# Scores over the full height of the array with zero-padded queries, and a gate product made while the hidden layer is read

## The chip, the core and the metric

One Trainium2 chip, one of its cores. The metric is device microseconds of one execution, a median over runs; lower is better. TensorE (PE, with its weight loads as PEld), VectorE (DVE), ScalarE (ACT), GpSimd (POOL) and SyncE (SP, which issues the DMAs) run side by side. Each takes its own instructions in order and waits on semaphores that others raise.

## What is computed

Two sequences of 1024 tokens with 128 features pass through half a transformer stack, one global attention, and the same half stack again. A half stack has six layers, each a local attention and a gated hidden layer (cut to what matters):

```python
def attn_layer(x, Wqkv, qs, ksc, Wo):        # 16 heads of 64, windows of 32 tokens
    q, k, v = heads(split(x @ Wqkv, 3))
    q = rotary(l2norm(q) * qs);  k = rotary(l2norm(k) * ksc)
    # each window's queries see their own window and the one before
    sim = einsum('bhwie,bhwje->bhwij', q, k_two_windows) * 8.0
    out = einsum('bhwij,bhwje->bhwie', softmax(masked(sim)), v_two_windows)
    return merge(out) @ Wo

def ffn_layer(x, g, bln, W1, b1, W2, b2):
    hg = layernorm(x, g, bln) @ W1 + b1      # 2 x 341 columns
    a, gate = split(hg, 2)
    return (a * gelu(gate)) @ W2 + b2

for i in range(6):
    x = attn_layer(shift_tokens(x), ...) + x
    x = ffn_layer(shift_tokens(x), ...) + x
```

## The kernel before

The 2048 tokens are 16 tiles of 128. The unit of work is a **slot**: one tile and one group of four heads. A layer has 64 slots, a half stack 384, both halves 768. Every engine runs the same loop `for m in range(FIRST, END): slot(h, m)`, written out by hand: in its slot m an engine does step A for slot m, step B for slot m - LAG_B, and so on, so the order of an engine's queue is the order of lines in its `slot`. Nothing is planned by a scheduler; semaphores alone tie the engines together.

TensorE's slot: three projections of q and k into QK2 (L495 to L497, two banks in turn), small transposes and down products in the spare part of a bank and the transposes of the probabilities (L508 to L528), the four transposes of rotated q and k (L537, into TPS_, one bank), the mask as a product (L584), the scores of the group's first half of heads (L573), probabilities times values (L603, "AV"), in some slots a product of the hidden layer (L622 to L624) or of WVO (L555), the values (L635, "V", into VPS, one bank), and last the scores of the second half (L573 again).

The four heads of a group lie as two pairs (`pr`); in a pair one head takes feature rows 0 to 63 of QT and KT and the other 64 to 127 (`hh`). A score product takes 64 rows, 32 queries and 64 keys. The two halves use different rows and add to the same bank of S2, and `scores_half` keeps them apart: the second starts only when the first has landed. Products in f32 are two records each, so a half is 16 records, in four column tiles of 32.

ScalarE's slot: V out of VPS (L714), QT and KT out of TPS_ (L719, L720), four exponentials (L727), squares (L735), then per four slots a logarithm and an exponential for the norms and the split of x (L745), per block the steps of the layer norm and gelu (L762), which needs a table load before and after it (L762, L763).

Four tiles make a **block** of 16 slots. Its hidden layer is 512 columns in three chunks, each with a linear and a gate part: six products in slots 45 to 50 of the block, each read by VectorE with its bias into LS or GS (L909); gelu over all of GS in slot 51; GpSimd multiplies GS and LS into HT, tile by tile (L435, slots 52 to 55); down products follow in slots 55, 59, 63 and 67. They are placed in a bank of QK2 between two projections: a product waits for the rotary products that VectorE makes out of that bank (L865 to L867, which wait for the squares of L735), and the next projection waits for VectorE's read.

WVO is the product of the value and output weights, one group in each of four slots of a layer, made in two halves around V (L555), read by VectorE (L914, L916).

Of the kernel before, what the change touches and what calls it, by code (L numbers as in the profile page):

```python
# [15 lines left out]
P = 128  # L16
# [24 lines left out]
LAG_ADD, LAG_RN, LAG_KN, LAG_T, LAG_QK, LAG_S, LAG_EXP, LAG_SUM, LAG_PR, LAG_PT, LAG_AV = 2, 5, 6, 8, 9, 10, 11, 12, 13, 14, 15  # L41
LAG_V, LAG_VR = 11, 12
# [38 lines left out]
def xn_item(m):  # L81

    for i in range(CT):
        b = block_at(m, XNT_AT + 2 * i)
        if b is not None:
            return b, i
# [9 lines left out]
def up_item(m):  # L96

    for k in range(6):
        b = block_at(m, UP_AT + k)
        if b is not None:  # L100
            return b, k // 2, 1 - k % 2
# [27 lines left out]
SEG, FILL = running(has_segment), running(has_fill)  # L129

# [11 lines left out]
def build(nc, x, wq, wk, wv, wqkv, wvt, qk_rows, qk_swap_rows, wo, ln_g, ln_b, w1, b1, w2,  # L142
          rope_cos, rope_sin, ident, masks, out):
    with ExitStack() as ctx:
# [50 lines left out]
        QT = sb("QT", [P, 4, 2, P])  # L195
# [16 lines left out]
        LS = sb("LS", [P, 3, CT * P])  # L212
        HT = sb("HT", [P, 3, CT * P])
# [10 lines left out]
        WA, WAT = [flat(t, 0, 3 * P).rearrange("p (a b) -> p a b", a=3) for t in (GS, LS)]  # L224
# [18 lines left out]
        wvo_half = sem("wvo_half"); scores_half = sem("scores_half"); wvo_ready = sem("wvo_ready"); tab_ready = sem("tab_ready")  # L243
# [13 lines left out]
        gelu_ready = sem("gelu_ready"); h_ready = sem("h_ready"); x_new = sem("x_new")  # L257
# [11 lines left out]
        N_SET = 6  # L269

        @block.sync
        def _(sp):
# [71 lines left out]
            for h in range(2):  # L344
# [9 lines left out]
                if h == 0:  # L354
                    sp.wait_ge(h_ready, HTILES)
# [7 lines left out]
        def _(pool):  # L363
            pool.memset(XSA[:, :, :], 0.0).then_inc(const_set, 1)
            pool.memset(KT[:, :, :], 0.0).then_inc(const_set, 1)
            pool.memset(ONE[:, :], 1.0).then_inc(const_set, 1)
# [23 lines left out]
            def slot(h, m):  # L390
# [36 lines left out]
                for i in range(CT):  # L427
                    b = block_at(m, GATE_AT + i)
                    if b is not None:
                        B = h * HBLOCKS + b  # L430
                        pool.wait_ge(gelu_ready, B + 1)
                        if B >= 1:
                            pool.wait_ge(x_new, CT * (B - 1) + i + 1)
                        cols = slice(i * P, (i + 1) * P)
# [268 lines left out]
        def _(act):  # L703
# [4 lines left out]
            def slot(h, m):  # L708
# [22 lines left out]
                if slot_active(n):  # L731
                    act.wait_ge(qk_done, N(n) + 1)
                    if n >= 2:
                        act.wait_ge(summed, N(n) - 1)
# [359 lines left out]
```

## Time and profile before

| | |
|---|---|
| median of 3 runs | 4003.78 us (3992.22 to 4009.86) |
| profiled execution | 4001.63 us, span of the trace 3999.6 us |
| mean granted TensorE clock | 0.957 |
| TensorE busy | 3726.4 us (93%) |
| VectorE busy | 2944.1 us (74%) |
| ScalarE busy | 2836.1 us (71%) |
| GpSimd busy | 2562.8 us (64%) |

A busy share is an average over the span: two half stacks with the global attention between them. An engine that is busy 93% may still work at half its clock or with loads in the open. The start times in the rows count from the start of the span.

### The profile page before, as it was taken

To read this page: it belongs to the slowest core of one execution; us is meant where nothing else is said; L and a number is where in the kernel's file an instruction comes from. 1 tells how busy PE (TensorE), PEld (TensorE's weight loads), DVE (VectorE), ACT (ScalarE), POOL (GpSimd) and SP (SyncE) were. 2 spreads that over 40 slices of the span, in tenths; PEclk is the share of its full clock that TensorE was granted. 3 is DMA by queue.
4 is the path that set the end of the run, shared out by engine and by line. 5 is a ranking of instruction groups with operands and counts; after the bars stand their busy time and mean duration, and the time that the engine had idled before them with its cause. 6 is when DMAs were issued, how large, how long until landed. Compare 5 with 4: busy or idle time off the path is not lost.

```text
span 3999.6 us, 175835 instructions
## 1 busy us (share of the span) xinstructions
PE 3726.4 (93%) x72227; PEld 2840.1 (71%) x72227; DVE 2944.1 (74%) x8367; ACT 2836.1 (71%) x10178; POOL 2562.8 (64%) x3274
## 2 busy tenths in 40 slices
PE   6999999999999999999669999999999999999997
PEld 4777777777777777777447777777777777777775
DVE  6877777777777777775457877777777777777773
ACT  3877776776777777776227777777777777777774
POOL 5766775775676676675106766766766765766663
PEclk8999999999999999999789999999999999999997
DMA  2001001001000100100001001001001001000000
GB/s 80 15 14 26 15 10 29 18 10 29 18 10 19 26 13 19 25 12 7 3 6 36 9 17 28 13 16 28 12 15 27 15 15 26 15 15 9 11 8 15
DMA packets 167546, 73.30 MB, mean 18 GB/s; under 512 B 117720, under 2 KB 164320, under 8 KB 166752
## 3 DMA queue, kind: packets, MB, share of 16 engines
q1 hardware_dynamic: 166752, 62.07, 6.3%
q8 instruction: 578, 9.47, 1.0%
q14 instruction: 216, 1.77, 0.2%
HBM read 35.81 MB, written 1.05 MB: 9 GB/s over the span
## 4 chain that ended last, share of the span: by engine, by line
PE 83%; ACT 9%; issue 3%; DVE 3%; POOL 1%; DMA 0%; SPq 0%; DVEq 0%; POOLq 0%
PE b_v L635 18%; PE b_s L573 12%; PE b_out L603 11%; PE b_t L537 9%; PE b_qk L495 7%; PE b_qk L496 4%; PE b_qk L497 4%; PE b_pt L528 4%; PE b_qk L622 3%; PE b_pt L523 3%; PE b_s L584 2%; ACT GS L762 2%; PE b_qk L555 2%; ACT PR L727 2%; PE b_qk L624 2%
## 5 line engine op out<-in xcount | busy, mean ns | idle before, releaser
L727 ACT ACTIVATE PR<-b_s,BIAS,RN 128x64 f32<-128x64 f32 x3072 | 1209.1, 412 | 66.5 <-DVE BIAS L849 63.5
L714 ACT ACTIVATE VR<-b_v 128x512 f32<-128x512 f32 x768 | 458.5, 597 | 836.6 <-PE b_v L635 835.9
L405 POOL TENSOR_TENSOR PR<-PR,RSUM 128x256 f32<-128x256 f32 x768 | 472.1, 615 | 887.6 <-DVE RSUM L923 887.6
L411 POOL TENSOR_TENSOR QKR<-QKC,QKS 128x512 f32<-128x512 f32 x768 | 983.8, 1281 | 16.5 <-DVE QKS L867 12.9
L635 PE MATMUL b_v<-WVO,XTF 128*32 128x128 f32 x24576 | 854.6, 281 | 0.0
L635 PEld LDWEIGHTS b_v<-WVO,XTF 128*32 128x32 f32 x24576 | 690.9, 113 | 106.5 <-issue 97.2
L845 DVE TENSOR_REDUCE b_s<-b_s 128x4 f32<-128x256 f32 x768 | 330.6, 430 | 559.3 <-PE b_s L573 556.0
L573 PE MATMUL b_s<-KT,QT 64*32 64x64 f32 x24576 | 669.9, 225 | 0.0
L727 ACT ACTIVATION_READ_ACCUMULATOR PR<-b_s,BIAS,RN 128x1 f32 x3072 | 648.1, 211 | 0.0
L573 PEld LDWEIGHTS b_s<-KT,QT 64*32 64x32 f32 x24576 | 417.2, 108 | 321.1 <-issue 315.8
L537 PE MATMUL b_t<-IDF,QKR 128*128 128x128 f32 x3072 | 478.6, 279 | 123.3 <-ACT KT L720 123.3
L865 DVE TENSOR_TENSOR QKC<-b_qk,TABC 128x512 f32<-128x512 f32 x768 | 531.0, 691 | 13.2 <-ACT SQ L735 10.2
L896 DVE TENSOR_REDUCE SS<-SQ 128x8 f32<-128x512 f32 x768 | 518.6, 675 | 0.0
L603 PE MATMUL b_out<-VR,PT 128*32 128x128 f32 x12096 | 510.6, 285 | 0.0
L735 ACT ACTIVATE SQ<-b_qk 128x512 f32<-128x512 f32 x768 | 470.5, 613 | 35.9 <-PE b_qk L497 35.8
L418 POOL TENSOR_TENSOR QKR<-QKR,RN 128x256 f32<-128x256 f32 x768 | 471.6, 614 | 0.0
L537 PEld LDWEIGHTS b_t<-IDF,QKR 128*128 128x128 f32 x3072 | 346.6, 143 | 159.2 <-POOL QKR L418 119.7
L495 PE MATMUL b_qk<-WQH,XTH 128*128 128x512 f32 x768 | 392.6, 511 | 44.7 <-DVE GRS L916 31.2
L603 PEld LDWEIGHTS b_out<-VR,PT 128*32 128x32 f32 x12096 | 296.3, 111 | 74.7 <-issue 7.0
L422 POOL TENSOR_TENSOR XTL<-XTF,XTH 128x128 fp32r<-128x128 f32 x192 | 87.7, 457 | 377.2 <-ACT XTH L745 377.2
L887 DVE COPY PT<-b_pt 128x256 f32<-128x256 f32 x768 | 317.9, 414 | 0.9 <-PE b_pt L528 0.9
L867 DVE TENSOR_TENSOR QKS<-b_qk,TABS 128x256 f32<-128x256 f32 x768 | 318.3, 414 | 0.0
(141 smaller groups left out, 6287.7 us busy)
## 6 DMA issues: line engine op xcount, KB each, us to landing
WQR<-wqkv SPq DMA_DIRECT2D x48, 256.0 KB, 3.1
XSA<-X SPq DMA_DIRECT2D x384, 32.0 KB
XSA<-X SPq DMA_DIRECT2D x384, 31.8 KB
WVT<-wvt SPq DMA_DIRECT2D x12, 512.0 KB, 4.5
WO<-wo SPq DMA_DIRECT2D x12, 512.0 KB, 5.7
XSA<-X SPq DMA_DIRECT2D x336, 0.2 KB
W<-w SPq DMA_DIRECT2D x12, 341.0 KB, 3.5
W<-w SPq DMA_DIRECT2D x12, 128.0 KB
```

The source lines that it names most:

```text
L405: pool.tensor_tensor(pr, pr, RSUM[:, s % 4, :].unsqueeze(1).unsqueeze(3).to_broadcast([P, 2, GH, WIN]), ALU.mult).then_inc(probs_ready, 1)
L411: pool.tensor_tensor(QKR[:, n % QKR_RING, :], QKC[:, n % 2, :], QKS[:, n % 2, :], ALU.add).then_inc(rot_added, 1)
L418: pool.tensor_tensor(kk, kk, RN[:, T % 4, g, GH:].unsqueeze(2).to_broadcast([P, GH, DH]), ALU.mult).then_inc(rot_ready, 1)
L495: mm(QK2[:, n % 2, :], XTH[:, T % 2, :], WQH[:, q % WQ_RING, :], start=True, stop=False)
L537: last = tr(TPS_[:, i * P:(i + 1) * P], QKR[:, s % QKR_RING, i * P:(i + 1) * P], IDF[:, :])
L573: last = mm(S2[rows, s % 2, i * KEYS:(i + 1) * KEYS], QT[dims, s % 4, pr, rows], keys, start=False, stop=True, skip_group_check=True)
L603: last = mm(OUTP[rows, 0:P], PT[:, s % 2, blk, rows], VR[:, vt, g, vw * P:(vw + 1) * P], start=(g == 0 and blk == 0), stop=(g == GROUPS - ...
L635: last = mm(VPS[i * WIN:(i + 1) * WIN, w * P:(w + 1) * P], XTF[:, T % XTF_RING, w * WIN:(w + 1) * WIN], WVO[:, i, g, :], start=True, stop= ...
L727: e = A(PR[:, s % 4, :, i, :], S2[:, s % 2, i * KEYS:(i + 1) * KEYS].rearrange("p (a b) -> p a b", a=2), ACT.Exp, bias=BIAS[:, s % 2, i:i ...
L735: A(SQ[:, n % 2, :], QK2[:, n % 2, :], ACT.Square).then_inc(squared, 1)
L865: dve.tensor_tensor(qc, raw, tab(TABC, 0, DH), ALU.mult)
L896: dve.tensor_reduce(SS[:, T % 2, g, :], SQ[:, n % 2, :].rearrange("p (h d) -> p h d", d=DH), AX.X, ALU.add).then_inc(summed, 1)
```

## The change

Scores: QT gets a second copy of each pair of queries. The tile is cleared once; ScalarE writes the first head's rows into copy 0 and the second head's rows into copy 1, so that in each copy the other head's rows stay zero. Every score product then takes all 128 rows of QT and KT, and both halves run one after the other ahead of AV; `scores_half` and the second stretch behind V go. QT and KT are copied out in the slot of their transposes instead of the next, which shortens the lags from the scores on by one.

Hidden layer: the three gate products come first (slots 47, 48, 49), gelu in slot 50, the three linear ones in slots 52, 53, 54. VectorE reads each linear product with its bias added and multiplied by GS, straight into HT, which gets two buffers. LS and GpSimd's product go. The down products move to slots 58, 62, 66, 70. On ScalarE the slot of gelu evacuates the next slot's V ahead of gelu, and in the slot after it QT and KT come first.

```diff
-LAG_ADD, LAG_RN, LAG_KN, LAG_T, LAG_QK, LAG_S, LAG_EXP, LAG_SUM, LAG_PR, LAG_PT, LAG_AV = 2, 5, 6, 8, 9, 10, 11, 12, 13, 14, 15
-LAG_V, LAG_VR = 11, 12
+LAG_ADD, LAG_RN, LAG_KN, LAG_T, LAG_S, LAG_EXP, LAG_SUM, LAG_PR, LAG_PT, LAG_AV = 2, 5, 6, 8, 9, 10, 11, 12, 13, 14
+LAG_V, LAG_VR = 10, 11
...
-STATS_AT, RSTD_AT, NEWTON_AT, XN_AT, XNT_AT, XNH_AT, XNL_AT = 20, 33, 34, 35, 36, 43, 44
-UP_AT, GELU_AT, GATE_AT, DOWN_AT = 45, 51, 52, 55
-WVO_AT, WVLOAD_AT, TAB_AT, W1_AT, ROWS_AT = 9, 14, 37, 37, 6
+STATS_AT, RSTD_AT, NEWTON_AT, XN_AT, XNH_AT, XNL_AT = 21, 34, 35, 36, 45, 46
+XNT_AT, UP_AT, GELU_AT, DOWN_AT = (39, 40, 43, 44), (47, 48, 49, 52, 53, 54), 50, 58
+WVO_AT, WVLOAD_AT, TAB_AT, W1_AT, ROWS_AT = 8, 13, 37, 40, 6
...
-FIRST, END = -4, SLOTS + 54
+FIRST, END = -4, SLOTS + 56
...
-            return b, k // 2, 1 - k % 2
+            return b, k % 3, 1 - k // 3
...
+def fills(B, k):
+    return FILL[B // HBLOCKS, BLOCK * (B % HBLOCKS) + UP_AT[k]]
...
-        QT = sb("QT", [P, 4, 2, P])
+        QT = sb("QT", [P, 4, 2, 2, P])
...
-        LS = sb("LS", [P, 3, CT * P])
-        HT = sb("HT", [P, 3, CT * P])
+        HT = sb("HT", [P, 2, 3, CT * P])
...
+            pool.memset(QT[:, :, :, :, :], 0.0).then_inc(const_set, 1)
...
-                        pool.tensor_tensor(HT[:, :, cols], GS[:, :, cols], LS[:, :, cols], ALU.mult).then_inc(h_ready, 1)
...
-                        pe.wait_ge(h_ready, CT * B + i + 1)
+                        pe.wait_ge(fill_read, fills(B, 5))
...
-                    scores(s, 0).then_inc(scores_half, 1)
+                    for hh in range(2):
+                        for pr in range(2):
+                            for w in range(WINS):
...
+                                last = mm(S2[rows, s % 2, i * KEYS:(i + 1) * KEYS], QT[:, s % 4, hh, pr, rows], keys,
+                                          start=False, stop=True, skip_group_check=True)
+                    last.then_inc(scores_done, 1)
...
-                s = m - LAG_S
-                if slot_active(s):
-                    pe.wait_ge(scores_half, N(s) + 1)
-                    scores(s, 1).then_inc(scores_done, 1)
...
+                def queries_keys(m):
+                    s = m - LAG_T
...
+                        for hh in range(2):
+                            dims = slice(DH * hh, DH * hh + DH)
+                            A(QT[dims, s % 4, hh, :, :], TPS_[dims, 0:2 * P].rearrange("p (a b) -> p a b", a=2), ACT.Copy)
...
+                held, holds = block_at(m - 1, GELU_AT) is not None, block_at(m, GELU_AT) is not None
+                if held:
+                    queries_keys(m)
+                    exponentials()
+                    squares()
+                else:
+                    values(m)
+                    exponentials()
+                    queries_keys(m)
+                    squares()
+                if holds:
+                    values(m + 1)
...
-                    act.wait_ge(fill_read, FILL[h, BLOCK * b + UP_AT + 5])
+                    act.wait_ge(fill_read, fills(h * HBLOCKS + b, 2))
...
-                    dve.tensor_scalar((LS, GS)[part][:, k, :], QK2[:, (m + 1) % 2, :], B1[:, k, l, part:part + 1], None, ALU.add).then_inc(fill_read, 1)
+                    made, bias = QK2[:, (m + 1) % 2, :], B1[:, k, l, part:part + 1]
+                    if part:
+                        dve.tensor_scalar(GS[:, k, :], made, bias, None, ALU.add).then_inc(fill_read, 1)
+                    else:
+                        B = h * HBLOCKS + b
+                        dve.wait_ge(gelu_ready, B + 1)
+                        dve.scalar_tensor_tensor(HT[:, B % 2, k, :], made, bias, GS[:, k, :], ALU.add, ALU.mult).then_inc(fill_read, 1)
```

## Rows read from the trace of the kernel before

**Rows 1.** The page, part 4: the chain that ended last, by engine.
```profile
...
PE 83%; ACT 9%; issue 3%; DVE 3%; POOL 1%; DMA 0%; SPq 0%; DVEq 0%; POOLq 0%
...
```

**Rows 2.** The waits of TensorE: waited for, us in total, times, longest us.
```profile
...
PE b_t L537 <- ACT KT L720: 123.3, 56, 3.4
...
PE b_qk L495 <- DVE GRS L916: 31.2, 48, 1.0
...
```

**Rows 3.** TensorE in order of time, one plain slot: start us, us, instruction.
```profile
...
945.35 0.50 PE L495 MATMUL b_qk<-WQH,XTH 128*128 128x512 f32 x1
...
946.47 0.60 PE L537 MATMUL b_t<-IDF,QKR 128*128 128x128 f32 x4
...
947.11 0.43 PE L573 MATMUL b_s<-KT,QT 64*32 64x64 f32 x16
947.47 0.64 PE L603 MATMUL b_out<-VR,PT 128*32 128x128 f32 x16
947.93 1.06 PE L635 MATMUL b_v<-WVO,XTF 128*32 128x128 f32 x32
948.92 0.43 PE L573 MATMUL b_s<-KT,QT 64*32 64x64 f32 x16
949.27 0.50 PE L495 MATMUL b_qk<-WQH,XTH 128*128 128x512 f32 x1
```

**Rows 4.** TensorE in order of time, in the slot behind a gelu.
```profile
...
937.04 0.63 PE L537 MATMUL b_t<-IDF,QKR 128*128 128x128 f32 x4 [2.57 <-ACT KT L720]
937.50 0.27 PE L584 MATMUL b_s<-MASK,IDB 128*128 128x256 bf16 x1
...
```

**Rows 5.** ScalarE in order of time, around the same gelu.
```profile
...
931.65 1.28 ACT L762 ACT_TABLE_LOAD   x1
...
935.74 0.60 ACT L714 ACTIVATE VR<-b_v 128x512 f32<-128x512 f32 x1
936.24 0.38 ACT L719 ACTIVATE QT<-b_t 128x256 f32<-128x256 f32 x1
...
936.76 0.42 ACT L727 ACTIVATE PR<-b_s,BIAS,RN 128x64 f32<-128x64 f32 x1
...
938.29 0.63 ACT L735 ACTIVATE SQ<-b_qk 128x512 f32<-128x512 f32 x1
```

**Rows 6.** Windows over that slot and the next: stretch, us, busy by engine, PEclk.
```profile
...
933.17:945.35 12.18, 9.61 (x188) 7.58 (x182) 8.04 (x21) 9.58 (x29) 8.81 (x12) 0.86 0.03 6
...
```

**Rows 7.** Windows within a stretch of scores, L573 alone; x counts those in flight.
```profile
...
1009.40:1009.46 0.06, 0.06 (x8) 0.06 (x12) 1.00 0.00 0
1009.46:1009.52 0.06, 0.06 (x12) 0.06 (x14) 1.00 0.00 0
...
```

**Rows 8.** Windows within a block of V, L635 alone.
```profile
...
952.52:952.63 0.11, 0.11 (x8) 0.11 (x8) 1.00 0.21 42
952.63:952.74 0.11, 0.11 (x12) 0.11 (x8) 1.00 0.23 47
...
```

**Rows 9.** Lines L573, then L635: weight loads, ns min/median/max.
```profile
...
L573 PEld LDWEIGHTS b_s<-KT,QT x24576: 102/107/174, 54.3 to 3938.6; 64*32 64x32 f32 x200
...
L635 PEld LDWEIGHTS b_v<-WVO,XTF x24576: 106/110/178, 61.1 to 3940.4; 128*32 128x32 f32 x200
...
```

**Rows 10.** VectorE in order of time: hidden-layer read, then rotary products.
```profile
...
927.41 0.75 DVE L909 TENSOR_SCALAR LS<-b_qk,B 128x512 f32<-128x512 f32 x1 [0.71 <-PE b_qk L624]
...
929.36 0.69 DVE L865 TENSOR_TENSOR QKC<-b_qk,TABC 128x512 f32<-128x512 f32 x1
...
930.30 0.41 DVE L867 TENSOR_TENSOR QKS<-b_qk,TABS 128x256 f32<-128x256 f32 x1
...
```

**Rows 11.** Groups by line and form: the split of x on ScalarE.
```profile
...
L745 ACT ACTIVATE XTH<-XTF 128x128 fp32r<-128x128 f32 x192 | 63.9, 333 | 17.8 <-DVE XTF L873 17.8
...
```

**Rows 12.** The chain, window 1838 to 1946 us: shares by line.
```profile
...
by line: issue 29.5%; PE b_v L635 11.4%; PE b_pt L523 8.4%; PE b_out L603 6.2%; PE b_s L573 5.2%; PE b_t L537 4.8%; POOL HT L435 4.5%; ACT VR L714 3.9%; POOL XN L399 2.4%; POOL XNL L426 2.3%; PE b_qk L622 2.0%; DVE ST L817 1.9%; ACT KT L720
...
```

**Rows 13.** GpSimd in order of time, at the start.
```profile
...
0.73 1.80 POOL L364 MEMSET XSA<- 128x2048 f32 x1 [0.29 <-POOLq L1088]
...
```

More of the change, by code:

```diff
@@ L223, in build @@
         MRAW = flat(GS, 0, 3 * GH * KEYS).rearrange("p (a b) -> p a b", a=3)
-        WA, WAT = [flat(t, 0, 3 * P).rearrange("p (a b) -> p a b", a=3) for t in (GS, LS)]
+        WA, WAT = [flat(t, 0, 3 * P).rearrange("p (a b) -> p a b", a=3) for t in (GS, HT)]
         GX, GXT = [flat(t, 0, SEQ).rearrange("p (a b) -> p a b", a=TPS) for t in (QKC, QKS)]
@@ L268, in build @@
         block = ctx.enter_context(nc.Block())
-        N_SET = 6
+        N_SET = 7
         @block.sync
@@ L454, in slot @@
                             if L >= 1:
-                                pool.wait_ge(gelu_ready, h * HBLOCKS + CT * l)
+                                pool.wait_ge(fill_done, fills(L * CT - 1, 5))
                             pool.tensor_tensor(hi, raw, ONE[:, 0:1].to_broadcast([P, HID]), ALU.mult).then_inc(w1_ready, 1)
@@ L522, in slot @@
                         for k, (lo, r) in enumerate(HCH):
-                            last = mm(MISC, HT[0:r, k, i * P:(i + 1) * P], W2[0:r, L % 2, k, :], start=(k == 0), stop=(k == 2))
+                            last = mm(MISC, HT[0:r, B % 2, k, i * P:(i + 1) * P], W2[0:r, L % 2, k, :], start=(k == 0), stop=(k == 2))
                     s = m - LAG_PT
@@ L556, in joined @@
                     return last
-                def scores(s, hh):
+                s = m - LAG_S
+                if slot_active(s):
                     T, g = s // GROUPS, s % GROUPS
@@ L561, in scores @@
                     base = (t % 2) * P
-                    dims = slice(DH * hh, DH * hh + DH)
-                    for pr in range(2):
-                        for w in range(WINS):
-                            rows = slice(w * WIN, (w + 1) * WIN)
-                            keys = KT[dims, g * 2 + pr, :]
-                            if w or t % 2:
-                                keys = keys[:, base + (w - 1) * WIN:base + (w + 1) * WIN]
-                            else:
-                                other = 2 * P // WIN if t % TPS == 0 else 2 * P // WIN - 1
-                                keys = keys.rearrange("p (a b) -> p a b", b=WIN)[:, 0:other + 1:other, :]
-                            i = 2 * hh + pr
-                            last = mm(S2[rows, s % 2, i * KEYS:(i + 1) * KEYS], QT[dims, s % 4, pr, rows], keys,
-                                      start=False, stop=True, skip_group_check=True)
-                    return last
-                s = m - LAG_S
-                if slot_active(s):
-                    t = (s // GROUPS) % TILES
                     kind = 1 if t % 2 else 2 if t % TPS == 0 else 0
@@ L721, in slot @@
-                s = m - LAG_EXP
-                if slot_active(s):
-                    T, g = s // GROUPS, s % GROUPS
-                    act.wait_ge(bias_ready, N(s) + 1)
-                    for i in range(GH):
-                        hh, pr = i // 2, i % 2
-                        e = A(PR[:, s % 4, :, i, :], S2[:, s % 2, i * KEYS:(i + 1) * KEYS].rearrange("p (a b) -> p a b", a=2), ACT.Exp, bias=BIAS[:, s % 2, i:i + 1],
-                              scale=RN[:, T % 4, g, 2 * pr + hh:2 * pr + hh + 1], accum_out=SUM[:, s % 4, i:i + 1])
-                    e.then_inc(exp_done, 1)
@@ new lines, in exponentials @@
+                def exponentials():
+                    s = m - LAG_EXP
+                    if slot_active(s):
+                        T, g = s // GROUPS, s % GROUPS
+                        act.wait_ge(bias_ready, N(s) + 1)
+                        for i in range(GH):
+                            hh, pr = i // 2, i % 2
+                            e = A(PR[:, s % 4, :, i, :], S2[:, s % 2, i * KEYS:(i + 1) * KEYS].rearrange("p (a b) -> p a b", a=2), ACT.Exp, bias=BIAS[:, s % 2, i:i + 1],
+                                  scale=RN[:, T % 4, g, 2 * pr + hh:2 * pr + hh + 1], accum_out=SUM[:, s % 4, i:i + 1])
+                        e.then_inc(exp_done, 1)
```

59 lines of the change are left out of this document (28 added, 31 removed).

## The prediction

> **What bounds the kernel now.** I read the page's chain of work that ended last first: TensorE carries most of it and ScalarE comes next [rows 1]. So the work of TensorE's queue and the places where it stands still decide. The waits view names the two places where it stands longest in the layers: the transposes of L537, held by ScalarE's copy into KT, and the first projection of a slot, held by VectorE after a WVO product [rows 2]. Then I went through one plain slot in order of time [rows 3]. The reader is to see there that TensorE is never idle, that the slot takes 3.92 us (945.35 to 949.27), and that the scores take two stretches of it, 947.11 to 947.47 and 948.92 to 949.27. Last I read the slot after a gelu, where the transposes wait 2.57 us [rows 4], and ScalarE's queue beside it: table load, gelu, table load, then the copies that TensorE waits for [rows 5]. That slot and the next take 12.18 us together where two plain ones take 7.84, with a mean granted clock of 0.86 [rows 6]: one gelu costs 12.18 - 7.84 = 4.34 us, of which 2.57 is idleness and 1.77 work at the lower of the two clock levels, 1.2 GHz, to which the clock fell after the idleness.
>
> **Part 1, the scores.** Sixteen products (32 records) per slot stay, with 64 columns and 32-column tiles; the contraction goes from 64 rows to 128 and the second half moves up to the first. Within a stretch, four more records are in flight every 0.06 us [rows 7], a round of the four tiles; the exact step that fits 0.36 us is 0.08 for the first and 0.056 for each later round, with about 0.11 for draining into another tile form. The two stretches cost 0.36 + 0.35 = 0.71 now [rows 3]. The new one has eight rounds, 0.08 + 7 x 0.056 = 0.47, and no drain behind it, since the AV products that follow have the same 128*32 form; they also save some 0.02 on their own first round. Per slot: -0.71 + 0.47 - 0.02 = -0.26 us. The drain into the projections at the slot's end remains, then behind V instead of behind scores.
>
> The unknown is the round with 128 rows. From below it cannot beat the 64-row round of 0.056, since the columns stay. From above the nearest row is V's round, 128*32 with 128 columns, 0.11 us [rows 8]. I take 0.056: V has twice the columns and twice the round, so nothing in V's round is left over for its weight load, and a weight load lasts 107 ns with 64 rows and 110 with 128 [rows 9]. On this point the Trainium skill speaks against the change: "TensorE: Matmul & The Clock Gate", Part 3, says that a weight load overlaps running matmuls only where the row group differs, and here every record would use all row groups. By that rule a round would carry its load in the open, which is rival D below; the trace disagrees so far, because V's eight loads per 0.11 us run under its own matmuls.
>
> This holds where TensorE is the bound. Of 768 slots, 48 hold a WVO product and then wait 31.2 / 48 = 0.65 us for VectorE [rows 2]; there the second stretch lay ahead of that wait, so its removal is given back and the slot only gains the longer first stretch, -0.36 + 0.47 - 0.02 = +0.09. Sum: 720 x -0.26 + 48 x 0.09 = **-183 us**.
>
> What must keep pace: in a slot with a hidden-layer product, VectorE reads the bank in 0.75 us [rows 10] while V takes 0.99 [rows 3], and the next projection waits for that read. The second scores stretch covered it too; without it some 0.1 us of cover is left. The new evacuation, an addition and product with GS, is not in the trace: between 0.69 (a two-tensor operation of the same size out of PSUM) and 0.75 [rows 10]; either fits, and whatever exceeds the cover costs its excess on 144 + 144 slots. It also waits for the gelu, which by the sum below is long done. ScalarE's copy of the queries becomes two copies of 64 partitions with the same 256 columns; 0.26 us each (936.24 to 936.76 holds QT and KT [rows 5]), so ScalarE gains 0.26 per slot; that a half-height copy is cheaper I don't assume. Its slot then has 0.50 + 3 x 0.26 + 1.53 + 0.5 = 3.3 us of work against 3.66 of TensorE: it fits, with little over.
>
> **Part 2, gelu.** Three gate products now come ahead of gelu (slots 47 to 49 of a block), gelu in slot 50, the linear ones in 52 to 54. Count from the start of TensorE's slot 51. ScalarE first evacuates V of slot 50 (waiting some 0.1 for its end, then 0.50), then the split of x and the two small RSTD steps that fall in this slot, three operations below 0.33 each [rows 11], 0.8 in all overlapped; then the table loads and gelu, 931.65 to 935.74 = 4.09 [rows 5], to 5.5. Then come the copies of slot 51 (3 x 0.26) and, by the 0.28 from the first exponential (936.76) to the transposes (937.04) [rows 4, 5], transposes at 6.5; the four exponentials take 1.53 (936.76 to 938.29) and let the mask of slot 52 go at 7.95; the square of slot 51 is over at 8.4. TensorE needs 3.66 for slot 51 and 1.0 to the transposes of slot 52: due at 4.65, so it waits 1.85. The mask is due 0.46 later (937.04 to 937.50 [rows 4]), 6.96, and waits 1.0, because slot 51's exponentials now stand behind gelu; before, they stood ahead of it. The linear product behind AV is due 0.20 + 0.47 + 0.55 later, 9.2, and needs slot 51's rotary products, which VectorE starts when the square is over and which take 929.36 to 930.71 = 1.35 [rows 10]: 9.8, a wait of 0.6. The reader should see the shape: one idle stretch of 2.57 becomes three, 1.85 + 1.0 + 0.6 = 3.5. Nothing reason gives me keeps the clock up: I expect it to fall as now, and to cost 1.77 less the 0.6 that slower work fills of the last wait, up to all of it: 1.1 to 1.8. One gelu then costs 4.6 to 5.3 us, I take 4.9, against 4.34: +0.56 x 46 (48 gelus, the last of each half lies in the drain) = **+26 us**. The bounds are 2 us (only the first wait, full clock) and 6.4 (clock low twice as long).
>
> **Part 3, what goes with it.** The gate products on GpSimd leave (four per block); GpSimd isn't on the chain except in the drain of each half, where they hold 4.5% of 108 us, 4.9 us [rows 12]. The linear evacuations after gelu give some back: -4 per half, **-8 us**, between -16 and +4 for both. HT gets two buffers, so the product no longer waits for the block before. One more clearing, of QT, like XSA's 1.80 us once [rows 13]: left at 0, at most 2. The lags shortened by one slot, the down products moved by three: the DMAs that shift new rows keep their three slots to the next layer, some 11 us. SyncE's queue waits for the same events as before but for the one load between the halves.
>
> **The sum.** The profiled execution took 4001.6 us around its span of 3999.6; 4001.6 - 183 + 26 - 8 = 3837. The median of the runs, 4003.8, lies 0.05% above the profiled one, so 3839 as a median.
>
> **Rivals.** *B, the gelu wait is healed:* the work ahead of gelu is done sooner, TensorE's waits stay short or split enough that the clock holds. One gelu costs 2 to 3.5: 46 x (2.75 - 4.34) = -73 in place of +26: 3740. For it: the idleness is split; against: it is longer in sum. *C, gelu goes deeper:* ScalarE, 0.26 fuller per slot, has not caught up when the next wait comes, or the clock stays low twice as long: 6.4 per gelu, +95: 3906. For it: 3.3 of 3.66; against: four slots per block hold down products and six hold hidden products, in which ScalarE has 0.6 to 1 us to spare. *D, slower:* the weight load of a 128-row tile does not hide, so a round of the scores takes V's 0.11: the stretch is 0.08 + 7 x 0.11 = 0.85, the slot -0.71 + 0.85 - 0.02 = +0.12 and a WVO slot +0.47, in sum +109; 4001.6 + 109 + 26 - 8 = 4129. It decides from a round of about 0.09 us on. Against it stand [rows 8, 9]. *E, nothing moves:* VectorE or ScalarE turns out to set the slot at what it is now, so that TensorE only waits more; the two had idle time in the plain slot, so little speaks for it: 3995 to 4010.
>
> **Chances.** Forecast 0.61, B 0.17, C 0.13, D 0.06, E 0.03. A measurement here tells about 0.5% from no change, 20 us. Faster: the first three but for a remainder, 0.90; same 0.03; slower 0.07. The forecast's own spread (gelu 4.3 to 5.6, drain, evacuation cover) is 3810 to 3870; with most of B and C the range is 3735 to 3910, which leaves out D, E and the far end of B.
>
> **What will show it.** Right for part 1: one stretch of scores of about 0.47 before AV, none after V, plain slots near 3.66 without idleness. For part 2: idleness at three lines in slot 52, on the transposes (behind KT), on the mask (behind the exponentials) and on the first linear product (behind the rotary products), and a clock that falls behind them once per block. Wrong would be: idleness of TensorE in the plain slots (then an engine beside it sets the pace), rounds of more than 0.06, a first projection that waits for the hidden layer's read, or a single short wait after gelu.

## The result, and the profile after

The changed kernel takes 3819.0 us against 4002.5 us, medians of four runs each, a ratio of 0.9541 with the interval [0.9518, 0.9565]: 183 us faster, 20 us below the 3839 forecast. The profiled execution takes 3820.6 us with a span of 3818.7.

The page of the kernel after: span, busy time by engine (part 1), the chain by engine (part 4, as [rows 1]), and two groups of part 5.

```profile
span 3818.7 us, 176374 instructions
...
PE 3510.5 (92%) x72227; PEld 2768.8 (73%) x72227; DVE 2883.6 (76%) x8367; ACT 3184.0 (83%) x10946; POOL 2383.1 (62%) x3083
...
PE 77%; ACT 12%; DVE 4%; issue 3%; POOL 3%; DMA 0%; SPq 0%; POOLq 0%; DVEq 0%
...
L626 PEld LDWEIGHTS b_v<-WVO,XTF 128*32 128x32 f32 x24576 | 682.0, 112 | 113.7 <-issue 105.4
...
L574 PEld LDWEIGHTS b_s<-KT,QT 128*32 128x32 f32 x24576 | 390.9, 112 | 161.8 <-issue 159.6
...
```

TensorE gave back 216 us of busy time and the kernel 183. ScalarE went from 71% busy to 83%, and its share of the chain from 9% to 12%. The weight loads of the scores (L574), now of 128 rows, last as long as V's (L626).

TensorE in order of time after: a plain slot, the slot behind a gelu, and the start of the next (as [rows 3] and [rows 4]).

```profile
886.54 0.50 PE L491 MATMUL b_qk<-WQH,XTH 128*128 128x512 f32 x1
...
887.55 0.60 PE L533 MATMUL b_t<-IDF,QKR 128*128 128x128 f32 x4
...
888.19 0.65 PE L574 MATMUL b_s<-KT,QT 128*32 128x64 f32 x32
888.66 0.62 PE L594 MATMUL b_out<-VR,PT 128*32 128x128 f32 x16
889.10 1.06 PE L626 MATMUL b_v<-WVO,XTF 128*32 128x128 f32 x32
890.08 0.51 PE L491 MATMUL b_qk<-WQH,XTH 128*128 128x512 f32 x1
...
893.32 0.63 PE L533 MATMUL b_t<-IDF,QKR 128*128 128x128 f32 x4 [2.05 <-ACT KT L712]
894.86 0.37 PE L563 MATMUL b_s<-MASK,IDB 128*128 128x256 bf16 x1 [0.92 <-ACT PR L721]
895.17 1.08 PE L574 MATMUL b_s<-KT,QT 128*32 128x64 f32 x32
896.02 1.08 PE L594 MATMUL b_out<-VR,PT 128*32 128x128 f32 x16
897.03 0.80 PE L613 MATMUL b_qk<-XNH,W1H 128*128 128x512 f32 x1
...
898.61 1.94 PE L626 MATMUL b_v<-WVO,XTF 128*32 128x128 f32 x32
900.47 0.62 PE L491 MATMUL b_qk<-WQH,XTH 128*128 128x512 f32 x1
...
```

The plain slot takes 3.54 us (886.54 to 890.08). It holds no small transposes; with them, as the one of [rows 3], a slot takes 3.66 where that took 3.92. Its scores are one stretch of 0.47 (888.19 to 888.66), nothing stands between V and the next projection, and TensorE is never idle. The slot behind the gelu takes 10.39. Its transposes wait 2.05 and its mask 0.92; from there on everything takes about twice as long, the scores 0.85 instead of 0.47, V 1.86 instead of 0.98. Windows over the two slots show the same by the granted clock (the last three columns are PEclk, DMA share and GB/s, as [rows 6]). The third line is the slot behind another gelu, and below it its first linear product:

```profile
...
890.08:900.47 10.39, 7.42 (x97) 4.94 (x93) 5.18 (x15) 8.60 (x27) 6.66 (x10) 0.68 0.03 7
900.47:905.29 4.82, 4.82 (x98) 3.62 (x95) 3.01 (x9) 4.00 (x15) 1.60 (x2) 0.97 0.02 7
...
819.64:828.11 8.47, 5.01 (x97) 3.40 (x93) 4.28 (x13) 8.39 (x27) 5.83 (x8) 1.00 0.01 3
```

```profile
826.21 0.50 PE L613 MATMUL b_qk<-XNH,W1H 128*128 128x512 f32 x1 [0.49 <-DVE QKS L876]
```

There the transposes and the mask wait the same 2.05 and 0.92, but the clock stays at 1.00, and the slot takes 8.47. (1.00 is the higher of the clock's two levels, 2.4 GHz; 0.68 is a mean over the slot of that and the lower, 1.2 GHz.) So it is behind 7 of the 42 gelus that have projections behind them; behind the other 35 the granted clock falls, and the slot takes 8.7 to 10.9. The mean of the 42 is 9.7, and the same slot with a hidden-layer product and no gelu ahead of it takes 4.6.

The waits after (engine, line, releaser: us in total, times, longest us; as [rows 2]):

```profile
...
PE b_t L533 <- ACT KT L712: 95.2, 48, 3.2
PE b_qk L491 <- DVE GRS L931: 48.0, 48, 1.0
...
PE b_s L563 <- ACT PR L721: 34.3, 44, 0.9
...
PEld b_qk L613 <- DVE QKS L876: 21.9, 48, 0.9
```

Both waits of [rows 2] are still there, the first 28 us shorter and the second 17 longer, and two others have come beside them: behind a gelu TensorE now waits for the copies (95.2 / 48 = 1.98 on average) and then for the exponentials (34.3 / 44 = 0.78). The wait for the rotary products is one of the weight load (21.9 / 48 = 0.46); the products themselves stand idle for the full 0.49 only where the clock stays up (the slot at 819.64), and in the slot at 890.08 not at all, since the slower AV products last as long. Each WVO slot waits 1.0 for VectorE, where it waited 0.65.

ScalarE around the same gelu (as [rows 5]):

```profile
887.92 1.28 ACT L771 ACT_TABLE_LOAD   x1
...
890.71 1.28 ACT L772 ACT_TABLE_LOAD   x1
892.01 0.77 ACT L711 ACTIVATE QT<-b_t 64x256 f32<-64x256 f32 x2
892.79 0.39 ACT L712 ACTIVATE KT<-b_t 128x256 f32<-128x256 f32 x1
893.07 0.40 ACT L721 ACTIVATE PR<-b_s,BIAS,RN 128x64 f32<-128x64 f32 x1
...
894.60 0.61 ACT L731 ACTIVATE SQ<-b_qk 128x512 f32<-128x512 f32 x1
...
```

From the first copy to the first exponential it is 1.06 (892.01 to 893.07), where the two copies before took 0.52 [rows 5].

**Where the time went.** Between the first and the last projection of each half the kernel gained 81 and 78 us; the way from the last projection of a half to the next half's first, or to the end, became 11.6 shorter each time; the start costs 1.1 more: 181, the difference of the two spans. A block without WVO takes about 71.6 instead of 75.5, one with it 81.6 instead of 83.8 (medians).

### The profile page after: what moved, and what is told of

Read it like the earlier page. It is cut to its first block, busy times and chain, and to the rows that moved or that the text cites. A ratio compares the mean times of both kernels' runs of the same rounds, so it can differ in the third digit from the quotient of the medians.

```text
span 3818.7 us, 176374 instructions
## 1 busy us (share of the span) xinstructions
PE 3510.5 (92%) x72227; PEld 2768.8 (73%) x72227; DVE 2883.6 (76%) x8367; ACT 3184.0 (83%) x10946; POOL 2383.1 (62%) x3083
## 4 chain that ended last, share of the span: by engine, by line
PE 77%; ACT 12%; DVE 4%; issue 3%; POOL 3%; DMA 0%; SPq 0%; POOLq 0%; DVEq 0%
PE b_v L626 16%; PE b_s L574 10%; PE b_out L594 8%; PE b_t L533 7%; PE b_qk L491 7%; PE b_qk L492 4%; PE b_qk L493 4%; PE b_pt L524 4%; PE b_qk L613 3%; PE b_pt L519 3%; ACT PR L721 3%; PE b_s L563 2%; PE b_qk L614 2%; PE b_qk L615 2%; ACT GS L771 2%
## 5 line engine op out<-in xcount | busy, mean ns | idle before, releaser
L626 PE MATMUL b_v<-WVO,XTF 128*32 128x128 f32 x24576 | 845.8, 278 | 0.0
L626 PEld LDWEIGHTS b_v<-WVO,XTF 128*32 128x32 f32 x24576 | 682.0, 112 | 113.7 <-issue 105.4
L711 ACT ACTIVATE QT<-b_t 64x256 f32<-64x256 f32 x1536 | 582.8, 379 | 24.1 <-PE b_t L533 14.6
L533 PE MATMUL b_t<-IDF,QKR 128*128 128x128 f32 x3072 | 472.2, 277 | 96.4 <-ACT KT L712 95.2
L574 PE MATMUL b_s<-KT,QT 128*32 128x64 f32 x24576 | 517.9, 226 | 0.0
L574 PEld LDWEIGHTS b_s<-KT,QT 128*32 128x32 f32 x24576 | 390.9, 112 | 161.8 <-issue 159.6
L594 PE MATMUL b_out<-VR,PT 128*32 128x128 f32 x12096 | 492.1, 279 | 0.5 <-DVE PT L896 0.5
L731 ACT ACTIVATE SQ<-b_qk 128x512 f32<-128x512 f32 x768 | 455.6, 593 | 27.1 <-PE b_qk L493 27.1
L533 PEld LDWEIGHTS b_t<-IDF,QKR 128*128 128x128 f32 x3072 | 361.9, 143 | 114.8 <-issue 110.9
L594 PEld LDWEIGHTS b_out<-VR,PT 128*32 128x32 f32 x12096 | 320.1, 113 | 3.5 <-issue 1.3
```

Source lines behind the costliest of these rows:

```text
L533: last = tr(TPS_[:, i * P:(i + 1) * P], QKR[:, s % QKR_RING, i * P:(i + 1) * P], IDF[:, :])
L574: last = mm(S2[rows, s % 2, i * KEYS:(i + 1) * KEYS], QT[:, s % 4, hh, pr, rows], keys, start=False, stop=True, skip_group_check=True)
L594: last = mm(OUTP[rows, 0:P], PT[:, s % 2, blk, rows], VR[:, vt, g, vw * P:(vw + 1) * P], start=(g == 0 and blk == 0), stop=(g == GROUPS - ...
L626: last = mm(VPS[i * WIN:(i + 1) * WIN, w * P:(w + 1) * P], XTF[:, T % XTF_RING, w * WIN:(w + 1) * WIN], WVO[:, i, g, :], start=True, stop= ...
L711: A(QT[dims, s % 4, hh, :, :], TPS_[dims, 0:2 * P].rearrange("p (a b) -> p a b", a=2), ACT.Copy)
```

## The experiments

The theory to test was the prediction's own: the scores' form carries the gain, the early copies are worth nothing, the gelu's new order costs a little. The rival: ScalarE's queue decides, and a change gains by what stands in it ahead of a gelu and behind it. Ratios are to the kernel before on the same chip; "one gelu" is a slot behind a gelu and the next, less two such slots without. The kernel before took 4002.5 us beside the change, 4000.2 beside runs 1 to 4, 3997.8 beside runs 5, 6, 8 and 9, and 3993.3 beside runs 7 and 10 to 12, so a difference of times between these groups is uncertain by up to 9 us.

**1 to 3. The scores and the copies, each without the rest.** The kernel before with padded queries and both score halves ahead of AV, the copies out of TPS_ left a slot behind their transposes:

```diff
...
-                            keys = KT[dims, g * 2 + pr, :]
+                            keys = KT[:, g * 2 + pr, :]
...
-                    scores(s, 0).then_inc(scores_half, 1)
+                    scores(s, 0)
+                    scores(s, 1).then_inc(scores_done, 1)
...
-                    A(QT[:, s % 4, :, :], TPS_[:, 0:2 * P].rearrange("p (a b) -> p a b", a=2), ACT.Copy)
+                    for hh in range(2):
+                        dims = slice(DH * hh, DH * hh + DH)
+                        A(QT[dims, s % 4, hh, :, :], TPS_[dims, 0:2 * P].rearrange("p (a b) -> p a b", a=2), ACT.Copy)
```

> The kernel before with the padded queries and both halves of the scores ahead of AV, all else as before: the copies of QT and KT still come in the slot after their transposes, behind V's evacuation, and the hidden layer is untouched. Theory A (the gain is the scores' form and place, the copies' slot is a side matter): 4002 - 183, some 3820 us. Theory B (the copies had to move): V's end to the next transposes is evacuation 0.5, three copies 0.78 and 0.28 more, 1.6 us with some start, and no stretch of scores lies behind V any more, so the transposes due at 1.0 us wait 0.4 to 0.6 in nearly every slot: 720 x (0.35 to 0.6) = 250 to 430 on top of 3820, so 4070 to 4250 us, slower than before.

4344.9 us, ratio 1.0863 [1.0836, 1.0889]: 345 slower, beyond even the 4250 that the rival allowed. TensorE's waits, two plain slots of TensorE, and ScalarE in the first of them:

```profile
PE b_t L538 <- ACT KT L718: 526.9, 558, 4.2
```

```profile
1025.98 0.51 PE L496 MATMUL b_qk<-WQH,XTH 128*128 128x512 f32 x1
...
1027.91 0.63 PE L538 MATMUL b_t<-IDF,QKR 128*128 128x128 f32 x4 [0.63 <-ACT KT L718]
...
1030.47 0.51 PE L496 MATMUL b_qk<-WQH,XTH 128*128 128x512 f32 x1
```

```profile
1026.12 0.60 ACT L710 ACTIVATE VR<-b_v 128x512 f32<-128x512 f32 x1 [0.43 <-PE b_v L636]
1026.61 0.75 ACT L717 ACTIVATE QT<-b_t 64x256 f32<-64x256 f32 x2
1027.38 0.38 ACT L718 ACTIVATE KT<-b_t 128x256 f32<-128x256 f32 x1
1027.66 0.40 ACT L725 ACTIVATE PR<-b_s,BIAS,RN 128x64 f32<-128x64 f32 x1
```

The two engines wait for each other in a ring: V ends (1025.98), ScalarE evacuates it, copies QT twice and KT, and only then are the next transposes let go (1027.91), because TPS_ is one bank. From V's end to the transposes it is 1.93; the transposes, mask, scores, AV and V behind them take 2.56 to 1030.47; together 4.49 in place of 3.92. The second stretch of scores behind V had covered 0.35 of that ring, and the copies were 0.53 shorter.

The same with the copies in the slot of their transposes, behind the exponentials:

```diff
...
-LAG_ADD, LAG_RN, LAG_KN, LAG_T, LAG_QK, LAG_S, LAG_EXP, LAG_SUM, LAG_PR, LAG_PT, LAG_AV = 2, 5, 6, 8, 9, 10, 11, 12, 13, 14, 15
+LAG_ADD, LAG_RN, LAG_KN, LAG_T, LAG_S, LAG_EXP, LAG_SUM, LAG_PR, LAG_PT, LAG_AV = 2, 5, 6, 8, 10, 11, 12, 13, 14, 15
...
-                s = m - LAG_QK
...
+                s = m - LAG_T
+                if slot_active(s):
+                    T, g = s // GROUPS, s % GROUPS
+                    act.wait_ge(rotT_done, N(s) + 1)
```

> The same with the copies moved into the slot of their transposes, behind the exponentials; the hidden layer, gelu (end of slot 51) and GpSimd's product as before. Theory A: 3820 us, as the changed kernel without its gelu cost and its shorter drain, each about 20 us. Theory B adds that behind gelu TensorE then waits for V's evacuation and not for the copies: 1.5 to 2 us per gelu instead of 4.3, so 46 x -2.3 = -106 on top: about 3715 us, faster than the changed kernel.

3800.5 us, 0.9503 [0.9483, 0.9522]: 15 us by the ratios and 19 by the times below the whole change, whose interval it just overlaps, 544 us away from run 1 by this one move, and between the two figures expected. That move alone, the same edit on the kernel before with nothing else:

> The kernel before with nothing but the copies of QT and KT moved into the slot of their transposes; scores with 64 rows in two stretches. Theory A: no change to speak of, 3990 to 4005 us, since the plain slots do not wait for the copies. Theory B: the transposes behind gelu no longer wait 2.57 us; V waits about 0.6 instead, the clock stays up, and 46 x (0.6 to 1 in place of 4.34) = -155 to -170: 3830 to 3850 us.

3837.4 us, 0.9594 [0.9578, 0.961]. It is worth 163 us, as the rival had it. In the slot behind a gelu and the next, by windows (columns as above), then ScalarE's queue around that gelu:

```profile
891.60:896.73 5.13, 4.14 (x98) 3.10 (x92) 4.89 (x12) 5.09 (x13) 4.93 (x7) 1.00 0.05 12
896.73:900.66 3.93, 3.93 (x98) 3.16 (x92) 3.24 (x10) 3.93 (x17) 3.27 (x5) 1.00 0.02 4
```

```profile
889.45 0.39 ACT L728 ACTIVATE QT<-b_t 128x256 f32<-128x256 f32 x1
889.71 0.40 ACT L729 ACTIVATE KT<-b_t 128x256 f32<-128x256 f32 x1
...
890.62 1.28 ACT L762 ACT_TABLE_LOAD   x1
...
894.71 0.60 ACT L714 ACTIVATE VR<-b_v 128x512 f32<-128x512 f32 x1
```

The copies now stand ahead of the gelu. TensorE runs on through transposes, mask, scores and AV, and the first thing that it needs from behind the gelu is V's bank: 46.8 us over 44 waits, 1.06 each. The clock stays up, here and behind 41 of the 42 gelus. One gelu costs 5.13 + 3.93 - 2 x 3.93 = 1.2 here, where it cost 4.3 [rows 6].

**4. The hidden layer's part.** The kernel after with the scores put back to two halves of 64 rows around V, one copy of the queries:

```diff
...
-                        for hh in range(2):
-                            dims = slice(DH * hh, DH * hh + DH)
-                            A(QT[dims, s % 4, hh, :, :], TPS_[dims, 0:2 * P].rearrange("p (a b) -> p a b", a=2), ACT.Copy)
+                        A(QT[:, s % 4, :, :], TPS_[:, 0:2 * P].rearrange("p (a b) -> p a b", a=2), ACT.Copy)
...
+                s = m - LAG_S
+                if slot_active(s):
+                    pe.wait_ge(scores_half, N(s) + 1)
+                    scores(s, 1).then_inc(scores_done, 1)
```

> The changed kernel with the scores put back: 64 rows, one copy of the queries, the second half behind V. What stays is the new order of the hidden layer and gelu, the product in the evacuation, and the copies' earlier slot. Theory A: part 1 undone, 3819 + 183 = about 4000 us. Theory B (the gelu order costs what the copies' slot would give): also near 4000, but by 46 x 4.9 us of gelu, to be seen as the same three waits (transposes, mask, first linear product) in the slot behind gelu.

3955.2 us, 0.9889 [0.9871, 0.9907], where both theories had about 4000. So the scores' form is worth 136 us within the change (3955.2 - 3819.0; 139 by the ratios). Against run 3, which also has the early copies, the new hidden layer with its order around gelu costs 118. TensorE's waits show what it undid:

```profile
PE b_t L532 <- ACT KT L718: 42.8, 44, 2.2
PE b_s L579 <- ACT PR L727: 40.5, 44, 0.9
```

In the slot of gelu the next V goes ahead of it and the copies of the slot after it come first behind it: what TensorE needs soonest is again behind the 4 us of table loads and gelu.

**5. The form or the place of the scores.** Run 2, but with the second half of the scores, in 128 rows, left behind V (against the kernel before, in TensorE's queue):

```diff
...
-                    scores(s, 0).then_inc(scores_half, 1)
+                    scores(s, 0)
...
                 s = m - LAG_S
                 if slot_active(s):
-                    pe.wait_ge(scores_half, N(s) + 1)
                     scores(s, 1).then_inc(scores_done, 1)
```

> The kernel before with early copies and padded queries, but the second half of the scores still behind V, without the wait for the first half. Theory A (the gain of a plain slot lies in the tile form, since two drains go, not in the place): plain slots of 3.66 as with both halves ahead of AV, and the same sum as that run, 3800 us. Theory B (the place matters: the stretch behind V gives ScalarE 0.35 us of lead for V's evacuation): the waits behind gelu are shorter than with both halves ahead, by up to 0.35 in each of two slots: 3765 to 3800 us. Theory C (the form is worth nothing, the shorter sum of stretches was): 3837 us as with early copies alone.

3798.8 us, 0.95 [0.9481, 0.9518], the same as run 2. The stretch ahead of AV:

```profile
946.66 0.43 PE L573 MATMUL b_s<-KT,QT 128*32 128x64 f32 x16
946.90 0.62 PE L603 MATMUL b_out<-VR,PT 128*32 128x128 f32 x14
```

It takes 0.24 for the 16 records that took 0.36 in 64 rows [rows 3]. What is gained is the one form, 128*32, from the scores to V, and not that the stretch moved.

**6 and 7. Gelu elsewhere.** The kernel after with gelu in slot 51 at the end of ScalarE's slot, behind its copies and squares, V's evacuation first in every slot, the down products three slots earlier and the steps of the norm one:

```diff
...
-XNT_AT, UP_AT, GELU_AT, DOWN_AT = (39, 40, 43, 44), (47, 48, 49, 52, 53, 54), 50, 58
+XNT_AT, UP_AT, GELU_AT, DOWN_AT = (38, 40, 42, 44), (47, 48, 49, 52, 53, 54), 51, 55
...
+                values(m)
                 if held:
                     queries_keys(m)
                     exponentials()
-                    squares()
                 else:
-                    values(m)
                     exponentials()
                     queries_keys(m)
-                    squares()
-                if holds:
-                    values(m + 1)
+                squares()
```

> The changed kernel with gelu in slot 51 and at the end of ScalarE's work of that slot (values, exponentials, copies, squares, then gelu), so that slot 52's transposes, mask and first linear product find slot 51's work done; down products in slots 55, 59, 63, 67, so that slot 51 holds one; the layer norm's small steps one slot earlier, so that slot 51 holds none of them. In the slot after, copies come ahead of exponentials. Theory A (the three waits are made by the order on ScalarE, and go with it): V of slot 52 waits for its evacuation 1.0 and the first linear product some 0.3, 1.3 per gelu in place of 4.97, the clock stays up: 3819 - 46 x 3.6 = about 3655 us. Theory B (ScalarE's sum of work binds, whatever the order): it takes 2 to 3 per gelu as in the run with early copies: 3690 to 3725 us.

3687.1 us, 0.9222 [0.9208, 0.9236]: 132 below the change, just under the rival's 3690 to 3725. At each gelu one wait of run 3's size is left, V's products for V's bank, 46.5 us over 44, 1.06 each; in 18 of the slots after, the first projection also waits 0.9 for VectorE's product into HT (15.8 us). The same kernel with 64-row scores, by the edit of run 4:

> The kernel of e5 with the scores put back: 64 rows, one copy of the queries, second half behind V. It asks what part 1 is worth where gelu's waits are small. Theory A (0.26 to 0.27 us of TensorE in each slot, as summed): 720 x 0.27 less what WVO slots give back, 183 to 190, so 3870 us. Theory B (with TensorE that much shorter ScalarE takes over, so the scores give only what they gave on top of early copies, 37 us): 3725 us.

3803.1 us, 0.9521 [0.9502, 0.954], between the 3725 and the 3870 expected. The form of the scores is worth 116 us in this order (120 by the ratios), and 37 between runs 3 and 2. The reason is in ScalarE's queue: with 64 rows V waits 12.4 us over 44, with 128 rows 46.5. A shorter slot of TensorE and longer copies both leave ScalarE later behind a gelu.

The cost of one gelu can be put side by side, by the starts of the first projection in each trace (means over the 42 gelus with projections behind them, as the slots differ from block to block):

| kernel | slot + next | without gelu | one gelu |
|---|---|---|---|
| before | 8.23 + 4.11 | 3.93 + 3.93 | 4.5 |
| after | 9.66 + 4.75 | 4.60 + 4.70 | 5.1 |
| 3, early copies alone | 5.16 + 3.97 | 3.93 + 3.93 | 1.3 |
| 2, with the scores | 6.06 + 4.55 | 3.66 + 3.66 | 3.3 |
| 4, after with 64 rows | 8.71 + 5.10 | 4.85 + 4.96 | 4.0 |
| 6, gelu in slot 51 | 6.07 + 5.11 | 4.60 + 4.70 | 1.9 |
| 7, the same with 64 rows | 5.38 + 4.95 | 4.86 + 4.96 | 0.5 |

With 44 such gelus (the wait of the mask comes 44 times) it explains the different prices of the scores: -183 + 44 x (5.1 - 4.0) = -135 where 136 was measured, and -183 + 44 x (1.9 - 0.5) = -121 where 116 was. It also gives the 118 between runs 3 and 4: 44 x (4.0 - 1.3) = 119. For runs 3 and 2 it gives -183 + 44 x (3.3 - 1.3) = -95 where 37 was measured. Of the rest, some 28 lie in the fifth and sixth slot after the one behind the gelu, in blocks without WVO: 4.14 and 3.95 on average in place of 3.66. There, in about half of these blocks, the first projection waits for VectorE's rotary products (0.4 to 0.7, once 2.1) and the next transposes another 0.2 to 0.3. In the whole run that first wait is:

```profile
PE b_qk L496 <- DVE QKS L865: 22.2, 33, 2.2
```

What holds the remaining 30 was not taken apart.

**8 and 9. Gelu without its tables.** A square in place of gelu and neither table load, in the kernel before and after:

```diff
...
-                    A(gs, gs, ACT.Gelu).then_inc(gelu_ready, 1)
-                    act.preload_act_table_set(TABLES)
+                    A(gs, gs, ACT.Square).then_inc(gelu_ready, 1)
```

> The kernel before with a square in place of gelu and no table loads: it leaves gelu out. ScalarE is free 2.57 us earlier, just the wait of the transposes, and the clock need not fall: 48 x -4.34 = -208, some 3795 us. If something else waited behind it, less.

> The changed kernel with a square in place of gelu and no table loads: it leaves gelu out. All three waits of the slot behind gelu (1.85, 1.0, 0.6) fall below zero when ScalarE is 2.57 us earlier: 48 x -4.97 = -239, some 3580 us. The difference of the two runs' gains is what the new order costs: about 30 us. If ScalarE's sum of work bound the block, much less than 239 would come back.

3867.2 us, 0.9669 [0.965, 0.9689], and 3648.1 us, 0.9121 [0.9103, 0.914]: 131 and 171 us, where 208 and 239 were expected. A wait of the first, then two of the second:

```profile
PE b_t L537 <- ACT KT L720: 46.9, 67, 1.1
```

```profile
PE b_qk L613 <- DVE QKS L875: 22.0, 44, 0.7
PE b_s L563 <- ACT PR L721: 16.0, 44, 0.9
```

In the kernel before, the slot behind the gelu falls to 3.96 on average, which gives 180 us; but some 60 come back in later slots, more than half of them two slots on, where the transposes now wait for the KT copy. In the kernel after, 2.57 us of table loads are gone from a chain in which the waits stand one behind the other (2.05, 0.92 and 0.49 at full clock), so a remainder stays: the mask and the first linear product still wait, and the slot takes 6.0 on average instead of 4.6. The second expectation had treated the three waits as if all ended together.

**10. Idleness and the clock.** The kernel after with 24 small products into an unused part of the bank, ahead of the transposes in the slot behind gelu, where TensorE would be idle:

```diff
...
+                    if block_at(m - 2, GELU_AT) is not None and slot_active(m):
+                        for _ in range(24):
+                            last = mm(PTB[:, 3 * P:4 * P], IDB[:, :], MASK[:, 0, 0:P], start=True, stop=True, skip_group_check=True)
```

> The changed kernel with 24 extra products of 128 columns (of constants, into a part of a bank that nobody reads) ahead of the transposes in the slot behind gelu, to fill some 1.4 to 2 us of the wait there. Theory A (the clock falls because TensorE idles, and costs 1.1 to 1.8 us per gelu): the clock stays up behind gelu in most blocks, -46 x 1.4 = some 3755 us. Theory B (the 0.9 and 0.5 us that stay idle bring it down all the same): 3810 to 3830 us, and later still if the extra products overrun the wait.

3766.0 us, 0.9431 [0.941, 0.9452]: 53 us below the change, 44 by the ratios, by added work alone. Windows over a slot behind a gelu and the next:

```profile
881.53:890.00 8.47, 6.35 (x122) 4.78 (x118) 4.28 (x13) 8.39 (x27) 5.82 (x8) 1.00 0.02 5
890.00:894.70 4.70, 4.70 (x99) 3.50 (x95) 3.74 (x11) 4.14 (x16) 2.43 (x3) 1.00 0.01 3
```

The clock stays at full speed, here and behind 38 of the 42 gelus, and the slot takes 8.47, as the seven of the kernel after in which the clock stayed up. The mean is 8.59 where it was 9.66, so the lower clock costs 1.1 per gelu (53 / 44 = 1.2 by the times, 44 / 44 = 1.0 by the ratios). Most of the rest of a gelu's 5.1 us is the waits.

**11. The second copy of the queries.** The kernel after without the copy for the pair's second head:

```diff
...
-                        for hh in range(2):
+                        for hh in range(1):
```

> The changed kernel with the first head's queries copied and the second head's copy left out: it leaves out the scores of every other head. ScalarE's slot is 0.26 shorter. Theory A (ScalarE is late only behind gelu): each gelu's last wait ends 0.26 earlier, 46 x -0.26 = -12, with the clock a little more: 3795 to 3810 us. Theory B (ScalarE sets the pace in many slots): up to 0.26 x 768 = 200 less, 3620 to 3780 us.

3755.0 us, 0.9399 [0.9382, 0.9415]: 64 us (57 by the ratios), a time in the range of theory B. The place is theory A's: of the 60 us by which the projections lie closer together, 48 are in the slots behind a gelu (8.6 on average instead of 9.7), and the plain slots still take 3.66. The transposes behind gelu wait 1.59 instead of 1.98. ScalarE in a plain slot:

```profile
949.46 0.38 ACT L711 ACTIVATE QT<-b_t 64x256 f32<-64x256 f32 x1
949.73 0.38 ACT L712 ACTIVATE KT<-b_t 128x256 f32<-128x256 f32 x1
949.99 0.60 ACT L731 ACTIVATE SQ<-b_qk 128x512 f32<-128x512 f32 x1
```

One copy less takes 0.53 off the slot (949.46 to 949.99, against 1.06 in the kernel after), and in 64 rows a copy is no shorter than in 128.

**12. The best of it.** Gelu in slot 51, and the second half of WVO also ahead of V, so that V covers VectorE's read of it:

```diff
...
                     joined(0).then_inc(wvo_half, 1)
+                    pe.wait_ge(wvo_half, GROUPS * (h * LAYERS + wi[0]) + wi[1] + 1)
+                    joined(1).then_inc(fill_done, 1)
...
-                if wi is not None:
-                    pe.wait_ge(wvo_half, GROUPS * (h * LAYERS + wi[0]) + wi[1] + 1)
-                    joined(1).then_inc(fill_done, 1)
```

> The kernel of e5 with both halves of a WVO product ahead of V, so that V covers VectorE's read. The next projection's wait of 1.0 us in 48 slots goes, the second half waits some 0.2 for the first to land, and one change of tile form goes: 48 x -0.85 = -41, 3645 us. If the second half's wait or VectorE's later slot eats it: 3670 to 3690 us.

3641.8 us, 0.9114 [0.9095, 0.9133]: 177 below the change (171 by the ratios), 45 below run 6, and 3 from the time expected. The 48 us of waiting for VectorE in the WVO slots are gone.

## Why the prediction was right, and where it was not

The time came out 20 us below the forecast. The forecast counts by place, and by place the two traces give: the slots behind a gelu and the next +27 (42 x 0.63, forecast +26), all other slots -185 (forecast -183), the ways out of the two halves -23 (forecast -8), the start +1. So the drain is nearly all of the miss. Counted by edit the picture is another: the prediction did not see on which edit the gain hangs.

- **The scores' stretch: right.** 0.47 with 128 rows and 128*32 tiles, no stretch behind V, no idleness in the plain slot. Rounds of 128 rows are as short as rounds of 64, so rival D (rounds of 0.11, 4129 us) fell. By the rule of the Trainium skill that the prediction names beside it ("TensorE: Matmul & The Clock Gate", Part 3) a weight load overlaps running products only where the row group differs. These rows show otherwise: eight rounds with loads of 112 ns over all row groups took 0.47. That the gain comes from the tile form is run 5's. The Trainium skill ("TensorEngine Tiling (Array Packing)", Key Properties) says that changing the mode drains TensorE. The rows agree with it: the 0.11 per change fitted in the prediction is close to the 0.12 that run 5's first stretch lost, and a slot with two changes fewer lost 0.27.
- **-183 for Part 1: right in the slots, but not what the form alone is worth.** Slots without a gelu are 0.27 shorter in the kernel after than in run 4 (3.66 and 3.92), and the WVO slots gave the stretch back, 1.0 of waiting instead of 0.65. But the step took every saved microsecond as kept wherever TensorE is the bound. Around a gelu ScalarE takes part of it back (5.1 against 4.0 in run 4), so the form was worth 136 us in the change, 116 and 37 in the other two orders. In the forecast that part is in the +26.
- **"The lags shortened by one slot": the step that failed.** The prediction put it among the edits at no cost and no gain, looked at its DMAs alone, and did not ask what the copies' earlier slot does to ScalarE's queue. Alone it is worth 163 us (run 3), and without it Part 1 is 345 us slower (run 1). That the sum held all the same is luck: Part 2 happened to count the copies in their new place, and gelu's new order gave most of their gain back. "It fits, with little over" was said of a sum, 3.3 us of ScalarE's work against 3.66; but in the old order the copies stand in a ring with V and the transposes, and a ring is as long as the work in it, whatever ScalarE's share. Had the copies stayed, rival E's mechanism, ScalarE setting the slot, would have come true and gone past it.
- **"ScalarE gains 0.26 per slot": mis-sized.** It gained 1.06 - 0.53 = 0.53.
- **Gelu: the shape right, the reading too narrow.** The waits stand at the places foretold: 1.98 and 0.78 for 1.85 and 1.0, and where the clock stays up 0.49 for the 0.6; where it falls, slower work fills the third, as the prediction allowed. The lower clock costs 1.1 per gelu (run 10), the low end of the 1.1 to 1.8 given; it falls behind 35 of the 42 gelus, not behind each. One gelu costs 5.1 for 4.9, against 4.5 for 4.34 before, and 44 have work behind them, not 46. So neither rival B nor C came. But +26 was a comparison with the order before. Against the early copies with the old order the new one costs 118 us (runs 4 and 3), with the scores in 128 rows still 15 to 19 (the change and run 2).
- **Part 3: the drain was mis-sized.** -8 was taken, 23 was measured (11.6 per half). Early copies alone (run 3) make the two ways out 7.5 and 4.7 shorter, run 4 makes them 9.8 and 8.6, so about half of it belongs to the copies, which the prediction did not count there. The gate product made by VectorE and the absent GpSimd product were not run alone. The evacuation with the product in it takes 751 ns, the end of the range given, and shows no wait of its own in a plain slot.

Put together by the runs, the -181 to the kernel before of runs 1 to 4 is -163 (copies a slot earlier) -37 (scores over the full height) +19 (gelu's new order); in another order of the same edits it is -163 +118 (gelu's new order) -136 (scores). What an edit is worth depends on what is there already. The forecast's sum was -183 +26 -8.

## What to carry to other kernels

A lag that a change shortens is an edit to each engine's queue: for every side engine, list which of the main engine's next operations wait behind its longest step, and put that step behind all that is needed soon. Waits that follow one another add up, and a ring (evacuate, copy, let the next transposes go, evacuate) is priced by its length and not by busy shares. An engine with room on the average gives back what the main engine gains where its long step stands, so the same edit was worth 136, 116 or 37 us here.

## What the hardware showed that was not expected

ScalarE's copies overlap or not by their rows. Two copies of 128 rows follow each other after 0.26 us though each lasts 0.38 to 0.39; a single copy of 64 rows and one of 128 as well (949.46 to 949.73). But two copies of 64 rows, of the lower and the upper half, start 0.39 apart, each when the one before has ended, and the copy behind them too (0.77 for the pair, then 892.79). The second half-height copy thus cost 0.53, twice a full one; why is open.

Dummy work made the kernel faster: with 24 products that nobody reads the granted clock stayed at 1.00 behind 38 of 42 gelus, where without them it stayed there behind 7, for 44 to 53 us. The waits alone do not tell when it falls: with the same 2.05 and 0.92 in the kernel after the clock was 0.68 in one slot (890.08) and 1.00 in another (819.64). With one wait of 2.02 (run 2) it was lower in 19 of the 42 pairs of slots behind a gelu, and with one of 0.99 (run 3) in 1.
